# 16-head attention steps: key projection issued ahead of the first pair's value products, block masks issued ahead of the bf16 copies

## The chip, the cores and the metric

The kernel runs on one core of one Trainium2 chip (trn2). The metric is the device time of one launch in microseconds; lower is better. Before the change the median of three runs is 3088.06 us (3066.25 to 3092.61).

## The reference, cut to what matters

The program is a stack of four layers on x (8 batches of 256 tokens, width 128). Each layer adds a gated attention block and a gated feed-forward block. The change lies in the feed-forward block of layer 0, which is itself an attention of 16 heads of 64 whose values and outputs are picked per token from 8 experts:

```python
    def _L0_ffn_ref(x, Wq, Wk, Wv, Ws, Wd, Wo):     # called with _layernorm(x)
        H, DH, E, K = (16, 64, 8, 2)
        q = jnp.einsum('btc,hdc->bhtd', x, Wq)
        k = jnp.einsum('btc,hdc->bhtd', x, Wk)
        ...                                          # v: two of 8 experts per token and head
        scores = jnp.einsum('bhid,bhjd->bhij', q * scale, k)
        probs = jax.nn.softmax(scores, axis=-1)
        attn = jnp.einsum('bhij,bhjd->bihd', probs, v)
        gate_o = jnp.einsum('btc,hec->bthe', x, Wd)
        _, sel_o = jax.lax.top_k(gate_o, K)
        mask_o = jax.nn.one_hot(sel_o, E, dtype=x.dtype).sum(axis=3)
        res = jnp.einsum('bthe,bthd,efd->bthf', mask_o, attn, Wo)
        return res.sum(axis=2)
```

## The kernel before, in words

The stages of the network run one after the other. All five engines have their own instruction list in program order, written by hand; they meet only at counting semaphores (the names in `done[...]`). The stage of the change is a loop over s = -2 .. 40 that calls `heads_pe`, `heads_act`, `heads_dve` and `heads_pool` (lines 752 to 956) on TensorE, ScalarE, VectorE and GpSimd. A step s with 0 <= s < 32 ("own") does four of the 16 heads of one batch (s // 4 is the batch, s % 4 the group of heads), as two pairs j = 0, 1. It is software-pipelined: in step s the queries and keys of step s + 2 are projected, the scores of step s + 1 are made once to find their row maxima, and the scores of step s are made again, transposed, for the exponential.

On TensorE a step issues, in this order:

- L806: the row maxima `negM` are transposed into the PSUM bank `misc`. It waits for `cr_k_ready`, the ScalarE copy of the projected keys (L882), since that copy reads the same bank.
- L798, `values(2s-1)`: the value products of the second pair of the step before. One PSUM bank, `values`, holds them, so each waits for `ex_normed`, the end of VectorE's division of the pair in front (L904 reciprocal, L907 product: "the norm").
- in s % 4 == 0 from s = 12 on, L817, the output projection of a finished batch.
- L830, from s = 8 on: 16 small products per step that gather the picked experts of step s - 8, with the block masks as moving operand, into `misc`. It waits for `l0f_maskblocks` (GpSimd) and `ex_shift_ready` (VectorE's copy of the transposed maxima out of `misc`, L911).
- L768 and L781/L785: scores of the next step, first pair; transposed scores of this step, first pair. L781 waits for `ex_shift_ready` too.
- L846: projection of the queries of step s + 2 into `misc`; ScalarE copies them out (L877, `cr_q_ready`).
- L768, L781/L785: the second pairs.
- L798, `values(2s)`; then L856: projection of the keys of step s + 2 into `misc`; ScalarE copies them out (L882, `cr_k_ready`).

VectorE in a step: L911 (`shift`, the copy of the maxima), the norm of pair 2s - 1, the maxima of the next scores (L894), the norm of pair 2s, and in the steps with s % 4 of 0 or 1 one round of the top-2 selection (`top2`, L1792 to L1798 or L1800, six instructions) for the output masks. L911 of the next step stands behind that round.

GpSimd in a step: L941 and L943, copies of the new queries and keys to bf16 (each waits for its ScalarE copy), then L953 twice: the block masks of step s - 7, which TensorE reads in the step after. They wait for `by_head`, loaded by DMA (L349), every second step.

ScalarE in a step: L872 (result of L830), exponentials of pair 2s (L867), L877, exponentials of pair 2s + 1 (L867), L882.

Of the kernel before, what the change touches and what calls it, by code (L numbers as in the profile page):

```python
# [20 lines left out]
B, S, D, P = 8, 256, 128, 128  # L21
# [56 lines left out]
def program(nc, x_in, ctx_in, gp_in, mask_in, maskT_in, weights_in, consts_in, causal_in, sel_in, experts_in, out):  # L78
# [4 lines left out]
    with scope:  # L83
# [8 lines left out]
        def w(name, rows=P):  # L92
            a, n = WC[name]
            return W[0:rows, a:a + n] if a < n_kept else late[0:rows, a - n_kept:a - n_kept + n]

        def c(name, rows=P):
            a, n = CC[name]
            return C[0:rows, a:a + n]
# [73 lines left out]
        qk64 = [qk[:, 0:4, :], qk[:, 4:8, :], qk_third[:, :, :]]  # L172
        qk64_bf = [qk_bf[:, 4 * i:4 * i + 4, :] for i in range(2)]
# [76 lines left out]
        def columns_of(T, b):  # L250
            return T[:, b * S:(b + 1) * S]
# [16 lines left out]
        def some(n):  # L268

            return not isinstance(n, int) or n > 0  # L270
# [481 lines left out]
        def heads_pe(pe, s):  # L752
# [3 lines left out]
            ep, own, nx, n2 = (0 <= s + d < 4 * B for d in (-1, 0, 1, 2))  # L756
# [15 lines left out]
            def turned(j):  # L772
                if some(2 * s + j - 1):
                    pe.wait_ge(done["ex_exped"], 2 * s + j - 1)
                if j == 0:
                    pe.wait_ge(done["ex_shift_ready"], s + 1)
                    pe.wait_ge(done["cr_k_ready"], s + 1)
                for t in range(NT):
                    for i in range(2):
                        rows = slice(64 * i, 64 * i + 64)  # L780
                        pe.matmul(bank[2 * j + i][:, t * S:(t + 1) * S], qk64[s % 3][rows, 2 + t, j * P:(j + 1) * P], qk64[s % 3][rows, j, :], start=t == 0, stop=False)  # L781
                for t in range(NT):
                    for i in range(2):
                        r = strip(2 * j + i)
                        mm = pe.matmul(bank[2 * j + i][:, t * S:(t + 1) * S], row_of[r, 0, :], shift[r, 0, :], start=False, stop=t == NT - 1)  # L785
                mm.then_inc(done["ex_scoredT"], 1)

            def values(n):
                b, h = n // 8, n % 8 * 2
                pe.wait_ge(done["ex_exped"], n + 1)  # L790
                if n % 8 == 0:
                    pe.wait_ge(done[f"l0f_v_loaded{b % 2}"], 16 * (b // 2 + 1))
                if some(n):
                    pe.wait_ge(done["ex_normed"], n)
                for t in range(NT):
                    for i in range(2):
                        for k in range(NT):
                            mm = pe.matmul(VO[:, (2 * t + i) * 65:(2 * t + i + 1) * 65], PX[:, n % 4 * 2 + i, k * S + t * P:k * S + (t + 1) * P],  # L798
                                           V65[b % 2][:, k, h + i, :], start=k == 0, stop=k == NT - 1)
                mm.then_inc(done["ex_valued"], 1)  # L800
# [48 lines left out]
                score_pair(1)  # L849
            if own:  # L850
                turned(1)
                values(2 * s)
            if n2:
                pe.wait_ge(done["cr_q_ready"], s + 3)
                for j in range(2):
                    mm = pe.matmul(MISC[:, j * S:(j + 1) * S], w("l0_wk")[:, (2 * c4 + j) * P:(2 * c4 + j + 1) * P], columns_of(yT_all, b), start=True, stop=True)  # L856
                mm.then_inc(done["ex_qk_projected"], 1)

        def heads_act(act, s):
            ep, own, nx, n2 = (0 <= s + d < 4 * B for d in (-1, 0, 1, 2))  # L860
            g = s - 8

            def exps(n):
                act.wait_ge(done["ex_scoredT"], n + 1)
                if some(n - 3):
                    act.wait_ge(done["ex_valued"], n - 3)
                act.activation(PX[:, n % 4 * 2:n % 4 * 2 + 2, :], ST[n % 2][:, :, :], ACT.Exp, scale=0.125).then_inc(done["ex_exped"], 1)  # L867

            if 0 <= g < 4 * B:
                act.wait_ge(done["l0f_g"], g + 1)  # L870
                c4 = g % 4
                act.activation(G_turned[:, :, 64 * c4:64 * c4 + 64], MISC[:, 0:S].rearrange("p (n q) -> p q n", q=4), ACT.Copy).then_inc(done["l0f_gT"], 1)  # L872
            if own:
                exps(2 * s)
            if n2:
                act.wait_ge(done["ex_q_projected"], s + 3)
                act.activation(qk64[(s + 2) % 3][:, 0:2, :], MISC[:, :].rearrange("p (g s) -> p g s", g=2), ACT.Copy).then_inc(done["cr_q_ready"], 1)  # L877
            if own:
                exps(2 * s + 1)
            if n2:  # L880
                act.wait_ge(done["ex_qk_projected"], s + 3)
                act.activation(qk64[(s + 2) % 3][:, 2:4, :].rearrange("p a (g n) -> p a g n", n=16),  # L882
                               MISC[:, :].rearrange("p (g a n) -> p a g n", a=2, n=16), ACT.Copy).then_inc(done["cr_k_ready"], 1)
# [48 lines left out]
                        dve.sem_inc(done["l0f_ocoef"], 1)  # L932

        def heads_pool(pool, s):
            if 0 <= s + 2 < 4 * B:
                v = s + 2
                one = c("ones")[:, 0:1].unsqueeze(2).broadcast_to([P, 2, S])
                pool.wait_ge(done["cr_q_ready"], v + 1)
                if some(4 * (v - 1)):
                    pool.wait_ge(done["ex_scored"], 4 * (v - 1))  # L940
                pool.tensor_tensor(qk64_bf[v % 2][:, 0:2, :], qk64[v % 3][:, 0:2, :], one, ALU.mult)  # L941
                pool.wait_ge(done["cr_k_ready"], v + 1)
                pool.tensor_tensor(qk64_bf[v % 2][:, 2:4, :], qk64[v % 3][:, 2:4, :], one, ALU.mult).then_inc(done["ex_bf_ready"], 1)  # L943
            g = s - 7
            if 0 <= g < 4 * B:
                t = g % 4 // 2
                if g % 2 == 0:
                    pool.wait_ge(done[f"l0f_on_loaded{t}"], 16 * (g // 4 + 1))
                if g >= 2:
                    pool.wait_ge(done["l0f_g"], g - 1)  # L950
                masks = by_head[:, t, g % 2 * 8:g % 2 * 8 + 8, 64:72].rearrange("p g (q a) -> p g a q", a=2)
                for a in range(2):
                    ins = pool.tensor_tensor(block_mask[:, g % 2, :, a, :].rearrange("p g (n q) -> p g n q", q=4),  # L953
                                             masks[:, :, a, :].unsqueeze(2).broadcast_to([P, 8, 8, 4]),
                                             delta8[:, :].unsqueeze(1).unsqueeze(3).broadcast_to([P, 8, 8, 4]), ALU.mult)
                ins.then_inc(done["l0f_maskblocks"], 1)

        def units(n):

            return max(0, min(n, B))  # L960
# [198 lines left out]
        def _(pe):  # L1159
# [110 lines left out]
            for s in range(-2, 4 * B + 9):  # L1270
                heads_pe(pe, s)
# [349 lines left out]
        def _(pool):  # L1621
# [47 lines left out]
            for s in range(-2, 4 * B + 9):  # L1669
                heads_pool(pool, s)  # L1670
# [532 lines left out]
```

## Time and profile before

| what | value |
|---|---|
| runs | 3088.06 us median of 3 (3066.25, 3088.06, 3092.61) |
| profiled execution | 3072.36 us, of which the span of instructions is 3070.6 us |
| granted TensorE clock, mean over the span | 0.896 |
| TensorE busy (matmul / weight load) | 2502.8 us (82%) / 1602.3 us (52%) |
| VectorE, ScalarE, GpSimd busy | 1771.9, 1177.6, 818.2 us |
| the 16-head stage | from about 508 to 925 us of the span |

The span leaves 1.8 us of the execution outside it. The profile gives for each instruction its start, its duration, its engine and line, and in brackets how long its engine was idle before it and whose result ended that. A matmul of fp32 operands appears as two to four records. TensorE's weight loads (PEld) are rows of their own and run beside the matmuls (PE). The granted clock is 1.00 at 2.4 GHz and 0.50 at 1.2 GHz.

### The profile page before, as it was taken

The numbers are of one execution on the slowest core, as the hardware profiler recorded it, in microseconds if no ns is written. First come the engines' busy times: TensorE is split into PE (matmuls) and PEld (weight loads), VectorE is DVE, ScalarE is ACT, GpSimd is POOL, SyncE is SP. The second block draws the span as 40 slices with busy tenths as digits, with TensorE's granted clock in tenths as the row PEclk, the third lists the DMA queues.
The fourth block names the chain that finished last, engine by engine and source line by source line (L and its number), as shares of the span: only waits on it lengthen the run. The fifth ranks groups of instructions, "written<-read, shape, count | busy, mean of one in ns | idle before, by whom it ended". The sixth has DMA issues, their size and how long they took to land.

```text
span 3070.6 us, 63626 instructions
## 1 busy us (share of the span) xinstructions
PE 2502.8 (82%) x26400; PEld 1602.3 (52%) x26400; DVE 1771.9 (58%) x4341; ACT 1177.6 (38%) x1706; POOL 818.2 (27%) x801
## 2 busy tenths in 40 slices
PE   3343466998986996899999999999997787698999
PEld 2222234767774553455555555555554455365776
DVE  2433494544426776677777777777774555564111
ACT  1111133322222332355555555555553423134333
POOL 0111144222224553333333333333331100321000
PEclk7555589999987998899999999999998888798999
DMA  2000043222121010000000000000000000100000
GB/s 102 3 3 3 0 137 140 75 57 86 54 63 33 24 29 4 2 4 2 4 2 4 4 2 4 2 5 2 4 2 1 1 1 8 49 2 1 1 8 7
DMA packets 71393, 72.10 MB, mean 23 GB/s; under 512 B 51024, under 2 KB 64336, under 8 KB 68688
## 3 DMA queue, kind: packets, MB, share of 16 engines
q1 hardware_dynamic: 71120, 68.15, 7.0%
q8 instruction: 209, 3.42, 0.5%
q14 instruction: 64, 0.52, 0.1%
HBM read 43.90 MB, written 24.25 MB: 22 GB/s over the span
## 4 chain that ended last, share of the span: by engine, by line
PE 70%; DVE 14%; issue 6%; POOL 5%; ACT 3%; DMA 1%; SPq 0%; POOLq 0%; DVEq 0%; ACTq 0%; PEldq 0%; another core or an unknown queue 0%
PE turned L476 11%; PE values L454 10%; PE pair L419 5%; PE pair L1441 4%; PE turned L1423 4%; PE misc L548 3%; PE turned L480 2%; PE values L798 2%; PE misc L575 2%; PE turned L781 2%; PE misc L529 2%; PE turned L486 2%; PE misc L512 1%; POOL rstd L1634 1%; PE pair L435 1%
## 5 line engine op out<-in xcount | busy, mean ns | idle before, releaser
L622 DVE TENSOR_REDUCE negM<-pair 128x2 bf16<-128x512 f32 x1152 | 745.3, 692 | 315.5 <-PE pair L419 246.9
L588 ACT ACTIVATE PX<-turned 128x1024 f32<-128x1024 f32 (+1 forms) x640 | 606.6, 999 | 540.3 <-PE turned L480 324.8
L476 PE MATMUL turned<-qk,kf 32*128 32x256 f32 (+1 forms) x5120 | 362.0, 396 | 8.2 <-ACT PX L588 3.2
L454 PE MATMUL values<-PX,values_of_heads 128*32 128x256 f32 (+1 forms) x4608 | 359.6, 385 | 0.3 <-ACT PX L588 0.3
L742 POOL TENSOR_TENSOR qk_bf<-mix,head_mask 128x1024 bf16<-128x1024 f32 x80 | 151.6, 1895 | 490.4 <-ACT mix L597 422.1
L476 PEld LDWEIGHTS turned<-qk,kf 32*128 32x128 f32 x5120 | 236.2, 185 | 83.7 <-issue 45.7
L419 PE MATMUL pair<-kf_bf,qk_bf 32*128 32x256 bf16 x2048 | 228.1, 273 | 8.0 <-DVE negM L622 6.1
L725 POOL TENSOR_TENSOR qk<-mix,head_mask 128x1024 f32<-128x1024 f32 x80 | 154.1, 1927 | 121.2 <-PE turned L480 108.2
L419 PEld LDWEIGHTS pair<-kf_bf,qk_bf 32*128 32x128 bf16 x2048 | 96.6, 93 | 128.5 <-DVE negM L622 67.1
L894 DVE TENSOR_REDUCE negM<-pair 128x2 bf16<-128x512 f32 x128 | 82.8, 692 | 115.0 <-PE pair L768 115.0
L2066 DVE SCALAR_TENSOR_TENSOR V64s<-pair,gates_all,V64s 128x128 f32<-128x128 f32 x128 | 36.1, 345 | 183.3 <-PE pair L1441 183.3
L1613 ACT ACTIVATE PX<-turned,W 128x512 f32<-128x512 f32 x128 | 87.6, 687 | 139.0 <-PE turned L1423 135.6
L454 PEld LDWEIGHTS values<-PX,values_of_heads 128*32 128x32 f32 x4608 | 91.4, 108 | 94.1 <-issue 65.4
L732 POOL TENSOR_TENSOR values_of_heads<-mix,C 128x128 f32<-128x128 f32 x160 | 61.5, 405 | 266.5 <-PE values L454 232.9
L480 PE MATMUL turned<-shift,row_of 32*128 32x256 bf16 (+1 forms) x2560 | 127.8, 266 | 0.0
L1633 POOL TENSOR_SCALAR rstd<-mv 128x16 f32<-128x16 f32 (+2 forms) x26 | 6.3, 243 | 446.9 <-DVE mv L1767 348.2
L1441 PEld LDWEIGHTS pair<-late,PX 128*128 128x128 f32 x1024 | 118.5, 192 | 11.1 <-issue 10.5
L1441 PE MATMUL pair<-late,PX 128*128 128x128 f32 x1024 | 119.8, 275 | 0.0
L1173 PE MATMUL turned<-C,mix 128*128 128x128 f32 x128 | 32.4, 428 | 106.1 <-DVE mix L1772 106.1
L1423 PE MATMUL turned<-on,late 128*128 128x512 f32 x256 | 116.6, 599 | 0.0
L867 ACT ACTIVATE PX<-turned 128x1024 f32<-128x1024 f32 x64 | 65.5, 1023 | 96.3 <-PE turned L785 96.3
L620 DVE TENSOR_REDUCE negM<-pair 128x1 bf16<-128x128 f32 (+1 forms) x256 | 73.9, 353 | 48.2 <-PE pair L435 48.2
(401 smaller groups left out, 4397.1 us busy)
## 6 DMA issues: line engine op xcount, KB each, us to landing
values_of_heads<-relay_on SPq DMA_DIRECT2D x16, 576.0 KB, 4.6
relay_mixed<-mix SPq DMA_DIRECT2D x8, 640.0 KB, 3.0
PX<-relay_mixed SPq DMA_DIRECT2D x8, 640.0 KB, 4.5
relay_on<-late SPq DMA_DIRECT2D x4, 1152.0 KB, 5.2
relay_on<-mix SPq DMA_DIRECT2D x4, 1152.0 KB, 5.2
relay_v<-V64s SPq DMA_DIRECT2D x4, 1040.0 KB, 5.5
relay_v<-late SPq DMA_DIRECT2D x4, 1040.0 KB, 5.7
V64s<-relay_v SPq DMA_DIRECT2D x4, 1040.0 KB, 8.1
```

What stands on the lines that cost most here:

```text
L419: mm = pe.matmul(PAIR[:, i, t * S:(t + 1) * S], qm_bf[v % 2][rows, ORDER[k], t * P:(t + 1) * P], kf_bf[v % 2][rows, :], start=True, stop=True)
L454: mm = pe.matmul(outs[r], V8[:, v % 2, t, 4 * r + ORDER[k], :], source[:, t * S:(t + 1) * S - q0], start=first, stop=last and not A.gp is ...
L476: pe.matmul(outs[t][r], kf[u % 2][strip(r), t * P:(t + 1) * P], qm[u % 2][strip(r), ORDER[k], first[t]:S], start=t == 0, stop=False)
L480: mm = pe.matmul(outs[t][r], row_of[strip(r), ORDER[k], :], shift[strip(r), k // 2, first[t]:S], start=False, stop=A.masks is None and t = ...
L548: mm = pe.matmul(MISC[:, a * S:(a + 1) * S], weight, data, start=True, stop=True)
L588: act.activation(PX[:, slot:slot + 2, 0:cols], ST[half][:, :, 0:cols], ACT.Exp, scale=8 ** -0.5).then_inc(done["ex_exped"], 1)
L622: ins = dve.tensor_reduce(M, PAIR[:, i, :].rearrange("p (t s) -> p t s", t=NT), X_AXIS, ALU.max, negate=True)
L725: pool.tensor_tensor(qm[v % 2], F[:, 0, :].unsqueeze(1).broadcast_to([P, 4, S]), head_mask[:, :].unsqueeze(2).broadcast_to([P, 4, S]), ALU ...
L742: pool.tensor_tensor(qm_bf[v % 2], F[:, 0, :].unsqueeze(1).broadcast_to([P, 4, S]), head_mask[:, :].unsqueeze(2).broadcast_to([P, 4, S]), ...
L1423: pe.matmul(bank[f], w("l3f_w1")[:, (i % E * 4 + f) * P:(i % E * 4 + f + 1) * P], yT_all[:, i // E * 512:(i // E + 1) * 512], start=True, ...
L1441: mm = pe.matmul(bank[4 + k % 2][:, t * P:(t + 1) * P], PX[:, k % 2 * 4 + f, t * P:(t + 1) * P], w("l3f_w2")[:, (k % E * 4 + f) * D:(k % E ...
L1613: act.activation(PX[:, i % 2 * 4 + f, :], bank[f], ACT.Gelu, bias=w("l3f_b1")[:, i % E * 4 + f:i % E * 4 + f + 1]).then_inc(done["l3f_gelu ...
```

## The change

In `heads_pe` the two matmuls of the key projection (L856 before, L855 now) move ahead of `values(2s)`, behind the transposed scores of the second pair. In `heads_pool` the two block-mask instructions (L953 before, L945 now) move ahead of the two bf16 copies. No instruction is added or removed, and no wait is changed.

```diff
@@ heads_pe
             if own:
                 turned(1)
-                values(2 * s)
             if n2:
                 pe.wait_ge(done["cr_q_ready"], s + 3)
                 for j in range(2):
                     mm = pe.matmul(MISC[:, j * S:(j + 1) * S], w("l0_wk")[:, (2 * c4 + j) * P:(2 * c4 + j + 1) * P], columns_of(yT_all, b), start=True, stop=True)
                 mm.then_inc(done["ex_qk_projected"], 1)
+            if own:
+                values(2 * s)
@@ heads_pool
         def heads_pool(pool, s):
-            if 0 <= s + 2 < 4 * B:
-                v = s + 2
-                ...
-                pool.wait_ge(done["cr_q_ready"], v + 1)
-                ...
-                pool.tensor_tensor(qk64_bf[v % 2][:, 0:2, :], qk64[v % 3][:, 0:2, :], one, ALU.mult)
-                pool.wait_ge(done["cr_k_ready"], v + 1)
-                pool.tensor_tensor(qk64_bf[v % 2][:, 2:4, :], qk64[v % 3][:, 2:4, :], one, ALU.mult).then_inc(done["ex_bf_ready"], 1)
             g = s - 7
             if 0 <= g < 4 * B:
                 ...
                 ins.then_inc(done["l0f_maskblocks"], 1)
+            if 0 <= s + 2 < 4 * B:
+                ...
```

TensorE, from the second pair of step 8 to the mask products of step 9, before. L785 ends the transposed scores, L798 are value products, L856 is the key projection, L806 the transposition of the maxima, L830 the mask products:

```order
L785 MATMUL turned<-shift,row_of 128x256 x4
L798 MATMUL values<-late,PX 128x65 [waits ex_normed,ex_exped]
L798 MATMUL values<-late,PX 128x65 x7
L856 MATMUL misc<-on,W 128x256 [waits cr_q_ready]
L856 MATMUL misc<-on,W 128x256
L806 MATMUL misc<-ident_bf,negM 128x128 [waits cr_k_ready,ex_max_taken]
L806 MATMUL misc<-ident_bf,negM 128x128
L798 MATMUL values<-late,PX 128x65 [waits ex_normed,ex_exped]
L798 MATMUL values<-late,PX 128x65 x7
L830 MATMUL misc<-late,values_of_heads 64x32 [waits l0f_gT,ex_shift_ready,l0f_maskblocks]
```

The same place after the change:

```order
L785 MATMUL turned<-shift,row_of 128x256 x4
L855 MATMUL misc<-on,W 128x256 [waits cr_q_ready]
L855 MATMUL misc<-on,W 128x256
L798 MATMUL values<-late,PX 128x65 [waits ex_normed,ex_exped]
L798 MATMUL values<-late,PX 128x65 x7
L806 MATMUL misc<-ident_bf,negM 128x128 [waits cr_k_ready,ex_max_taken]
L806 MATMUL misc<-ident_bf,negM 128x128
L798 MATMUL values<-late,PX 128x65 [waits ex_normed,ex_exped]
L798 MATMUL values<-late,PX 128x65 x7
L830 MATMUL misc<-late,values_of_heads 64x32 [waits l0f_gT,ex_shift_ready,l0f_maskblocks]
```

The key projection now stands in front of the first group of value products; between the two groups of value products only the transposition L806 is left.

GpSimd, two steps of the loop around s = 11, before (L941, L943: bf16 copies of queries and keys; L953: block masks):

```order
L941 TENSOR_TENSOR qk_bf<-qk_third,C 128x512 [waits ex_scored,cr_q_ready]
L943 TENSOR_TENSOR qk_bf<-qk_third,C 128x512 [waits cr_k_ready]
L953 TENSOR_TENSOR late<-values_of_heads,delta 128x8x32 [waits l0f_g,l0f_on_loaded0]
L953 TENSOR_TENSOR late<-values_of_heads,delta 128x8x32
L941 TENSOR_TENSOR qk_bf<-qk,C 128x512 [waits ex_scored,cr_q_ready]
L943 TENSOR_TENSOR qk_bf<-qk,C 128x512 [waits cr_k_ready]
```

And after the change:

```order
L945 TENSOR_TENSOR late<-values_of_heads,delta 128x8x32 [waits l0f_g,l0f_on_loaded0]
L945 TENSOR_TENSOR late<-values_of_heads,delta 128x8x32
L955 TENSOR_TENSOR qk_bf<-qk_third,C 128x512 [waits ex_scored,cr_q_ready]
L957 TENSOR_TENSOR qk_bf<-qk_third,C 128x512 [waits cr_k_ready]
L945 TENSOR_TENSOR late<-values_of_heads,delta 128x8x32 [waits l0f_g]
L945 TENSOR_TENSOR late<-values_of_heads,delta 128x8x32
```

The masks of a step now stand in front of that step's copies instead of behind them. VectorE, ScalarE and the DMA queue keep their order.

## Rows read from the trace of the kernel before

**Rows 1.** The page: the span, and its chain by engine.
```profile
span 3070.6 us, 63626 instructions
...
PE 70%; DVE 14%; issue 6%; POOL 5%; ACT 3%; DMA 1%; SPq 0%; POOLq 0%; DVEq 0%; ACTq 0%; PEldq 0%; another core or an unknown queue 0%
```
**Rows 2.** Busy time of all engines, steps 0 to 7 and steps 8 to 30.
```profile
520.20:598.40 78.20, 71.26 (x576) 53.98 (x576) 42.06 (x94) 25.92 (x32) 17.19 (x17) 1.00 0.15 45
598.40:883.50 285.10, 256.10 (x2510) 201.49 (x2511) 131.30 (x282) 82.15 (x113) 83.00 (x95) 0.94 0.23 68
```
**Rows 3.** Timeline, from step 16 to step 17: start, us, engine, line, work [idle before].
```profile
704.50 0.60 ACT L877 ACTIVATE qk<-misc 128x512 f32<-128x512 f32 x1
...
705.59 0.39 PE L785 MATMUL turned<-shift,row_of 32*128 32x256 bf16 x4
...
705.91 2.00 PE L798 MATMUL values<-V64s,PX 128*128 128x65 f32 x16
706.02 1.02 ACT L867 ACTIVATE PX<-turned 128x1024 f32<-128x1024 f32 x1 [0.92 <-PE turned L785]
...
707.74 1.08 PE L856 MATMUL misc<-on,W 128*128 128x256 f32 x4
707.94 0.18 DVE L904 RECIPROCAL rden<-values 128x4 f32<-128x4 f32 x1 [1.82 <-PE values L798]
708.16 0.42 DVE L907 TENSOR_TENSOR late<-values,rden 128x256 f32<-128x256 f32 x1
...
708.86 0.60 ACT L882 ACTIVATE qk<-misc 128x512 f32<-128x512 f32 x1 [1.82 <-PE misc L856]
...
709.53 1.19 POOL L943 TENSOR_TENSOR qk_bf<-qk,C 128x512 bf16<-128x512 f32 x1 [3.32 <-ACT qk L882]
...
709.60 0.27 PE L806 MATMUL misc<-ident_bf,negM 128*128 128x128 bf16 x2 [0.78 <-ACT qk L882]
...
709.73 1.97 PE L798 MATMUL values<-V64s,PX 128*128 128x65 f32 x16
...
710.69 1.60 POOL L953 TENSOR_TENSOR late<-values_of_heads,delta 128x256 f32<-128x256 f32 x2
711.04 0.75 DVE L1798 SCALAR_TENSOR_TENSOR values_of_heads<-values_of_heads,OT 128x256 f32<-128x256 f32 x1
711.82 0.29 DVE L911 COPY shift<-misc 128x256 bf16<-128x256 bf16 x1
...
712.34 1.58 PE L830 MATMUL misc<-late,values_of_heads 128*64 128x32 f32 x32 [0.65 <-POOL late L953]
```
**Rows 4.** Timeline, from step 0 to step 1, where there are no block masks yet.
```profile
525.33 1.86 PEld L798 LDWEIGHTS values<-V64s,PX 128*128 128x128 f32 x16 [0.21 <-issue]
...
527.37 0.18 DVE L904 RECIPROCAL rden<-values 128x4 f32<-128x4 f32 x1 [1.81 <-PE values L798]
...
530.93 0.29 DVE L911 COPY shift<-misc 128x256 bf16<-128x256 bf16 x1
...
531.29 0.76 PEld L781 LDWEIGHTS turned<-qk 64*128 64x128 f32 x8
```
**Rows 5.** A step without top-2 in front: the mask products of step 11.
```profile
636.48 1.01 PEld L830 LDWEIGHTS misc<-late,values_of_heads 128*64 128x64 f32 x32 [0.27 <-POOL late L953]
```
**Rows 6.** The load of `by_head`: count, KB each, us to landing.
```profile
values_of_heads<-relay_on SPq DMA_DIRECT2D x16, 576.0 KB, 4.6
```
**Rows 7.** TensorE in single steps (L806 to L806): us, PE busy, granted clock.
```profile
621.10:634.30 13.20, 11.77 (x107) 0.87 0.00 1
...
722.70:734.30 11.60, 10.15 (x106) 1.00 0.01 2
...
860.20:873.30 13.10, 11.70 (x106) 0.87 0.20 46
```
**Rows 8.** Two VectorE lines of the stage: duration ns min/median/max.
```profile
L907 DVE TENSOR_TENSOR late<-values,rden x32: 424/424/426, 527.6 to 849.1; 128x256 f32<-128x256 f32 x32
...
L1798 DVE SCALAR_TENSOR_TENSOR values_of_heads<-values_of_heads,OT x8: 424/746/748, 530.5 to 861.6; 128x256 f32<-128x256 f32 x8
```

More of the change, by code:

```diff
@@ L934, in heads_pool @@
         def heads_pool(pool, s):
-            if 0 <= s + 2 < 4 * B:
-                v = s + 2
-                one = c("ones")[:, 0:1].unsqueeze(2).broadcast_to([P, 2, S])
-                pool.wait_ge(done["cr_q_ready"], v + 1)
-                if some(4 * (v - 1)):
-                    pool.wait_ge(done["ex_scored"], 4 * (v - 1))
-                pool.tensor_tensor(qk64_bf[v % 2][:, 0:2, :], qk64[v % 3][:, 0:2, :], one, ALU.mult)
-                pool.wait_ge(done["cr_k_ready"], v + 1)
-                pool.tensor_tensor(qk64_bf[v % 2][:, 2:4, :], qk64[v % 3][:, 2:4, :], one, ALU.mult).then_inc(done["ex_bf_ready"], 1)
             g = s - 7
@@ L956, in heads_pool @@
                 ins.then_inc(done["l0f_maskblocks"], 1)
+            if 0 <= s + 2 < 4 * B:
+                v = s + 2
+                one = c("ones")[:, 0:1].unsqueeze(2).broadcast_to([P, 2, S])
+                pool.wait_ge(done["cr_q_ready"], v + 1)
+                if some(4 * (v - 1)):
+                    pool.wait_ge(done["ex_scored"], 4 * (v - 1))
+                pool.tensor_tensor(qk64_bf[v % 2][:, 0:2, :], qk64[v % 3][:, 0:2, :], one, ALU.mult)
+                pool.wait_ge(done["cr_k_ready"], v + 1)
+                pool.tensor_tensor(qk64_bf[v % 2][:, 2:4, :], qk64[v % 3][:, 2:4, :], one, ALU.mult).then_inc(done["ex_bf_ready"], 1)
         def units(n):
```

## The prediction, made before the changed kernel ran

> **What bounds the kernel now.** I read the page first: TensorE carries 70% of the chain that ended last, so in most stages a wait of TensorE is paid in full [rows 1]. Then the windows of the stage that the change touches. Steps 0 to 30 of the 16-head loop fill 363 us of the 3070.6; TensorE is busy 91% in steps 0 to 7 and 90% in steps 8 to 30, every other engine at most half, and the granted clock is 1.00 in the first part and 0.94 in the second [rows 2]. So TensorE is the bound, with idle spots that come back in each step. Then the timeline from one step to the next, which shows the spots [rows 3]. The first: L806 is 0.78 us late because it waits for ScalarE's copy of the keys, L882. The second: L830 is 0.65 us late because GpSimd made the block masks (L953) behind the bf16 copy L943. The change aims at these two. What the reader is to see is who stands right behind the two releasers: VectorE finished the norm (L904, L907) at 708.58, and the shift copy L911 at 711.82 + 0.29 = 712.11, only 0.23 us before L830 started. VectorE is nearly as late as GpSimd.
>
> **The key projection moved.** All times from T = 705.91, the moment TensorE has issued the transposed scores of the second pair (L785) and is free for what follows.
>
> The projection itself: it waits for `cr_q_ready`, which L877 gives at 704.50 + 0.60 = 705.10, 0.8 us before T, so it starts at T [rows 3]. It takes 1.08 us, and ScalarE is busy with its exponentials until 707.04 = T + 1.13, so L882 runs from about T + 1.2 to T + 1.8, and L943 ends near T + 2.9. Both are off TensorE's path then; L806 no longer waits for L882.
>
> The value products start 1.08 us later and end at T + 3.08 instead of T + 2.00. Now the norm: L904 starts 0.03 us behind the last product and L907 ends 0.64 us after that start [rows 3]. With the products 1.08 later the norm ends at T + 3.11 + 0.64 = T + 3.75. The second group of value products must wait for it, since one bank holds them. A release by VectorE takes 0.07 us (L911 ends at 531.22, the load of L781 starts at 531.29 [rows 4]), so they start at T + 3.82. Before they started at 709.73 = T + 3.82. The 0.78 us is not gained: the wait for ScalarE is replaced by a wait for the norm that ends at the same moment. L806 (0.27 us) runs inside it. This holds in all 30 steps that project keys (0 to 29), with or without a top-2 round: 0.0 us, at most 0.1 us each either way, since two releases of about 0.1 us are exchanged.
>
> The top-2 steps are worse. In s % 4 = 0 and 1 (16 of the 30 steps) VectorE does a round of top-2 between the norm and L911 of the next step. From L904's start to L911's start takes 3.56 us without block masks beside it [rows 4] and 711.82 - 707.94 = 3.88 us with them [rows 3]. The whole row of VectorE instructions starts 1.08 us later now, so:
>
> - steps 0, 1, 4, 5 (no block masks): L781 started at 531.29, 0.07 us behind L911, 5.96 us after T = 525.33 [rows 4]; it was bound by the shift copy already. The whole delay is paid, nearly 1.06 us: 4 x 1.06 = 4.2 us.
> - steps 8, 9, 12, 13 .. 28, 29 (12 steps): L830 started at T + 6.43 [rows 3]. Now L911 starts at T + 3.11 + 3.56 = T + 6.67, ends at T + 6.96, and L830 follows at T + 7.03: 0.6 us later, 12 x 0.6 = 7.2 us. I take 3.56, not 3.88, because the masks move away from L1798: it took 0.42 us alone and 0.75 beside L953 [rows 8]. If another of the six is stretched in its place, it is 0.93 us, 11.2 us in all; if releases are quicker by 0.1, 6 us.
>
> **The block masks moved.** GpSimd made them behind L943. Now those of a step follow L943 of the step before, end near T + 2.9 + 1.3 = T + 4.2, and are read one step later: the wait of L830 for GpSimd is gone everywhere. In top-2 steps the shift copy replaces it (above). In the others it was short: 0.27 us at the weight load, about 0.1 of it real, as value products end at that time anyway [rows 5]; 6 such steps give back 0.6 us, at most 1.6. Queued behind the masks are now the bf16 copies. Masks wait for `by_head`, whose load takes 4.6 us [rows 6] and is issued about one and a half steps (15 us) before the masks are asked for in the new order, and the copies have 3 us and more before L768 reads them. No cost; if that cover were gone, L768 would be late by up to 4.6 us in every second step. The order of SP's queue is unchanged.
>
> The Trainium skill (GPSIMD Engine Reference, Specifications) says that GpSimd shares its SBUF interfaces with VectorE and that the two collide when VectorE reads two SBUF inputs. The trace agrees for L1798. L907 has one input in PSUM, so by this rule the norm keeps its 0.42 us although the masks now run beside it; without the rule one would add 0.33 us in 23 steps, 7.6 us.
>
> **The clock.** In the windows of steps 8 to 30 seven steps that do full work hold a stretch at 1.2 GHz (mean 0.76 to 0.87), the first and the last of them shown beside a clean one [rows 7]. They take 13.1 to 14.7 us where their like take 11.6 (one 12.6 against 11.1): 13.8 us lost in all, 2.0 each. Six of the seven are among the 11 full ones that follow a top-2 step, where TensorE idles 0.78 + 0.65 us before the small products of L830; one among 11 others; none in steps 0 to 7. After the change the idle time there is about 0.4 + 1.2 us, in one stretch right ahead of L830, so I expect more falls: two or three more of the 11, none or one in the early steps: 3 x 2.0 = 6 us. Bounds: all seven go (-13.8), or all 11 fall and the four early ones too (9 x 2.0 = +18).
>
> The sum: 4.2 + 7.2 - 0.6 + 6 = +17 us. Against the profiled execution: 3072.4 + 17 = 3089. That execution lies 16 us below the median of the runs, and the runs themselves spread over 26 us. I put the base at the mean of all four, 3080, and predict 3097 us.
>
> **Rivals.**
> 1. *The clock gives back more than VectorE takes: not slower.* Place: the steps after top-2. TensorE's pauses, two of 0.78 and 0.65 us, become one short and one long; in the 14 other steps one is shortened. If the clock fell because two pauses lay close together, all seven falls go: 11 - 13.8 = -3 us, 3077. It decides from six falls fewer on. For it: none of the steps 0 to 7, with about one pause, fell. Against it: total idle time grows.
> 2. *The clock falls in every step behind top-2*: 11 + 18 = +29 us, 3109. For it: longer pause ahead of L830. Against: 6 of 11 fell before, so where the pause lies in time matters too. On this side stands the skill's TensorE: Matmul & The Clock Gate, "A second HAM failure mode": brief idling between groups of matmuls makes the clock swing between its levels. The seven falls here, with no pause over 0.8 us, agree.
> 3. *Masks beside the norm stretch L907* from 0.42 to 0.75 us in 23 steps, which both groups of products then wait for: +7.6 more, 3105. Against it: L907 is 424 to 426 ns in all its rows [rows 8].
> 4. *The change does what it aims at*: both waits go and nothing takes their place: 30 x 0.78 + 12 x 0.65 = 31 us, with the clock 45: 3035 to 3049. Only if the second value products could start before the norm; the code forbids it.
>
> **How the numbers follow.** Forecast 0.50, rival 1 0.15, rival 2 0.20, rival 3 0.11, rival 4 0.04. A measurement of this kernel tells about 1% (31 us) from no change. Faster by over 1%: rival 4, 0.04. Slower by over 1%: half of rival 2 and the upper ends of the forecast and of rival 3, 0.20. Within 1%: 0.76. The range 3072 to 3126 takes in rival 1 and rival 2 with the spread of the runs (13 us either way) and leaves out 2 in 10.
>
> **What would show it.** In the changed profile: L806 waits for nothing; the second L798 of a boundary waits about 0.5 us for DVE L907; L830 in steps 9, 10, 13, 14 .. waits for DVE L911, over 1 us; L953's successor L945 is waited for by nobody; clean steps behind top-2 take 12.2 us (11.6 now) and 11.0 in the early steps (10.0 now), the others stay at 11.1 and 9.8. Wrong would be: second value products that start before T + 3.7, L911 that starts no later than before, or a stage that gets shorter at the same clock.

## The result, and the profile after

The changed kernel takes 3096.9 us (median of 20 runs, 3081.4 to 3117.7); the kernel before, timed beside it, 3068.9 us (20 runs, 3056.9 to 3092.6). The ratio is 1.0074, with a 95% interval of 1.005 to 1.0097: slower, by 15 to 30 us. The first three runs of the kernel before lay high; over 20 runs its median is 19 us lower than the one shown ahead of the prediction.

The profiled execution took 3096.55 us. First the page: the span, and the chain by engine, which answer to [rows 1].

```profile
span 3094.8 us, 63626 instructions
...
PE 74%; DVE 15%; issue 4%; POOL 3%; ACT 3%; DMA 1%; SPq 0%; POOLq 0%; DVEq 0%; ACTq 0%; PEldq 0%; another core or an unknown queue 0%
```

GpSimd's share of the chain fell from 5 to 3%, TensorE's and VectorE's rose. The span is 24.2 us longer. From here on a step is measured on TensorE from the end of one second pair of scores (the start of its L785) to the next, since L806 has changed its place in the step. The 31 steps from the second pair of step 0 to that of step 31 take 384.1 us where they took 367.5: 16.6 of the 24.2 us. Another 0.9 come ahead of them and 6.7 behind, in stages that the change leaves alone. The stretch behind step 31 lasted 2172 to 2191 us in the profiles of this study, whatever the kernel, so the 6.7 us tell nothing.

The whole stretch, before and then after (the first row is of the kernel before; columns as in [rows 2]: length, busy time of PE, PEld, DVE, ACT, POOL, granted clock, DMA share, GB/s):

```profile
525.00:892.00 367.00, 331.12 (x3124) 258.93 (x3122) 172.44 (x377) 107.86 (x145) 100.04 (x112) 0.95 0.22 64
```

```profile
525.00:892.00 367.00, 328.63 (x2965) 261.36 (x2961) 156.80 (x361) 104.10 (x140) 90.65 (x108) 0.91 0.21 62
```

The granted clock fell from 0.95 to 0.91. TensorE was hardly idler: in the same 367 us it was busy 2.5 us less (331.1 and 328.6), but got through fewer matmul records (3124 and 2965). The place of [rows 3] in the changed kernel, one step later (step 17 to step 18, a timeline). The first two rows are of one step earlier: the block masks that the last row reads, and the L830 of step 17, which ran at the full clock:

```profile
718.68 1.24 POOL L945 TENSOR_TENSOR late<-values_of_heads,delta 128x256 f32<-128x256 f32 x2
...
722.46 1.12 PE L830 MATMUL misc<-late,values_of_heads 128*64 128x32 f32 x32 [0.96 <-issue]
...
727.28 0.39 PE L785 MATMUL turned<-shift,row_of 32*128 32x256 bf16 x4
...
727.61 1.13 PE L855 MATMUL misc<-on,W 128*128 128x256 f32 x4
...
728.36 1.97 PEld L798 LDWEIGHTS values<-V64s,PX 128*128 128x128 f32 x16
728.57 1.90 PE L798 MATMUL values<-V64s,PX 128*128 128x65 f32 x16
728.77 0.60 ACT L883 ACTIVATE qk<-misc 128x512 f32<-128x512 f32 x1
729.45 1.04 POOL L957 TENSOR_TENSOR qk_bf<-qk,C 128x512 bf16<-128x512 f32 x1 [1.53 <-ACT qk L883]
...
730.30 0.28 PE L806 MATMUL misc<-ident_bf,negM 128*128 128x128 bf16 x2
730.44 1.24 POOL L945 TENSOR_TENSOR late<-values_of_heads,delta 128x256 f32<-128x256 f32 x2
730.50 0.18 DVE L905 RECIPROCAL rden<-values 128x4 f32<-128x4 f32 x1 [2.68 <-PE values L798]
730.72 0.42 DVE L908 TENSOR_TENSOR late<-values,rden 128x256 f32<-128x256 f32 x1
...
731.29 1.97 PE L798 MATMUL values<-V64s,PX 128*128 128x65 f32 x16 [0.71 <-DVE late L908]
...
732.91 0.42 DVE L1797 TENSOR_TENSOR values_of_heads<-values_of_heads,t2s 128x256 f32<-128x256 f32 x1
...
733.94 0.29 DVE L912 COPY shift<-misc 128x256 bf16<-128x256 bf16 x1
...
734.33 1.92 PE L830 MATMUL misc<-late,values_of_heads 128*64 128x32 f32 x32 [1.07 <-issue]
```

Most pieces stand near where the prediction put them. L806 waits for nothing. The second value products wait 0.71 us for the norm (L908). The masks that L830 reads are made a step ahead now: L945 ended at 718.68 + 1.24 = 719.92, 14.4 us before L830 starts (the L945 at 730.44 makes those of the next step). L830 stands idle for 1.07 us and starts 0.10 us behind the end of the shift copy (733.94 + 0.29 = 734.23); the view calls this "issue", since the wait for several semaphores is not traced back to L912, but the masks, its other releaser, were long ready. What I had too small is in the last row: L830 takes 1.92 us instead of 1.12, because the clock fell to 1.2 GHz there. Falls like this one make most of the 16.6 us.

The table sets apart the lengths without and with a fall. "Clean" is the length that a kind of step has again and again at a clock of 1.00 (where a kind never came clean in the kernel itself, the length is taken from runs below with filler: from e4 and e8 for the changed kernel behind top-2's second round, step 30 among them, and from e3 for steps 30 and 31 of the kernel before).

| kind of step (top-2 round in front) | how many | clean before, us | clean after, us |
|---|---|---|---|
| no masks, behind round 1 / 2 | 2 / 2 | 9.95 / 10.06 | 10.55 / 10.66 |
| no masks, behind no round | 3 | 9.81 | 9.68 |
| masks, behind round 1 | 6 | 11.58 | 11.76 |
| masks, behind round 2 | 5 | 11.58 | 11.87 |
| masks, behind no round | 6 | 11.06 | 10.73 |
| masks and output projection | 5 | 13.44 | 13.31 |
| steps 30 and 31 | 1 / 1 | 10.86 / 8.55 | 11.16 / 8.55 |
| sum of steps 1 to 31 | 31 | 349.8 | 352.0 |
| measured | | 367.5 | 384.1 |
| lost at 1.2 GHz | | 17.7 | 32.1 |

So 2.2 us are direct and 14.4 us are clock. Nine of the 31 steps were over a microsecond longer than clean before, fifteen after, and step 20 held a fall that lasted longer and cost 4.4 us:

```profile
718.50:730.30 11.80, 10.12 (x108) 8.13 (x108) 6.49 (x15) 3.63 (x5) 3.31 (x5) 1.00 0.23 51
752.70:770.40 17.70, 16.32 (x126) 13.71 (x125) 4.45 (x11) 3.63 (x5) 3.24 (x5) 0.71 0.36 128
862.90:876.20 13.30, 11.92 (x124) 9.88 (x123) 4.48 (x11) 3.63 (x5) 3.27 (x5) 1.00 0.23 91
```

The first row is a clean step of 11.8 us. The second and third are two steps of one kind (20 and 28), 17.7 and 13.3 us long, at a clock of 0.71 and 1.00.

Where the falls lie: of the 16 steps behind a top-2 round 7 fell before and 11 after; of the 15 others 2 before (19, 31) and 4 after (7, 20, 23, 24). The four cost 10.7 us, the two 4.1, so 6.6 of the 14.4 us came in steps whose own pauses did not grow: step 7 idles 0.71 us where it idled 0.78.

### The profile page after: what moved, and what is told of

It is laid out like the page before. It is cut to its first block, busy times and chain, and to the rows that moved or that the text cites. A ratio compares the mean times of both kernels' runs of the same rounds, so it can differ in the third digit from the quotient of the medians.

```text
span 3094.8 us, 63626 instructions
## 1 busy us (share of the span) xinstructions
PE 2523.6 (82%) x26400; PEld 1623.1 (52%) x26400; DVE 1763.5 (57%) x4341; ACT 1178.3 (38%) x1706; POOL 811.4 (26%) x801
## 4 chain that ended last, share of the span: by engine, by line
PE 74%; DVE 15%; issue 4%; POOL 3%; ACT 3%; DMA 1%; SPq 0%; POOLq 0%; DVEq 0%; ACTq 0%; PEldq 0%; another core or an unknown queue 0%
PE turned L476 11%; PE values L454 10%; PE pair L419 5%; PE values L798 4%; PE pair L1442 4%; PE turned L1424 4%; PE misc L548 3%; PE turned L781 2%; PE turned L480 2%; PE misc L575 2%; PE misc L529 2%; PE turned L486 2%; POOL rstd L1635 1%; PE misc L512 1%; PE pair L435 1%
```

## The experiments

Two questions: which half of the change makes the loss, and whether the clock follows TensorE's pauses. The numbers behind "Measured" are ratios: the time of the run over that of the kernel before, timed beside it on the same chip, with the 95% interval. 0.1% is 3 us. Counts of falls and lengths of steps come from one profile of each kernel. In the kernels with filler, the extra matmuls compute nothing that is used; all else is computed as before in every run.

**e1: TensorE's part alone; e2: GpSimd's part alone.** e1 keeps `heads_pool` of the kernel before, e2 its `heads_pe`.

```diff
 heads_pe in e1 (as in the changed kernel)        heads_pool in e2 (as in the changed kernel)
-                values(2 * s)                    -  bf16 copies, then block masks
             if n2: ... key projection            +  block masks, then bf16 copies
+            if own:
+                values(2 * s)
```

> Only TensorE's part of the change; GpSimd keeps its old order. The changed kernel's stage has 2 us of direct loss by its clean steps (I forecast 11) and about 20 us of 1.2 GHz stretches. Theory A: TensorE's part carries all of it, because with the projection early the bf16 copy L957 is early too and the block masks behind it are ready anyway: +22 us against the kernel before, steps of the same lengths as in the changed kernel (10.73, 11.76, 13.3 us). Rival: the mask order matters (masks later, L830 waits for GpSimd): more than +22 us, and L830 shows waits for POOL.

> Only GpSimd's part of the change; TensorE keeps its old order. L830 then waits for the shift copy of VectorE instead of the masks: 0.2 us earlier in the 12 masked steps behind a top-2 round, 0.1 us in six others: -3 us direct. Theory A (TensorE's part makes the loss): -3 us, clock falls as before, so -10 to +5. Rival (the masks' new place makes the loss): +10 us or more.

Measured: e1 1.0065 (1.0036 to 1.0095), its steps 384.1 us, to 0.1 us the changed kernel's (in part by chance: its falls lie in 14 steps, not all of them the same). e2 0.998 (0.9954 to 1.0006), no difference that can be told from none; its clean steps are 0.02 to 0.2 us shorter than before (11.45, 11.56 and 10.86 us). TensorE's part carries the loss. With the projection early the copy L957 is early too and the masks behind it come in time in either order, so GpSimd's half of the change decides nothing beside the other.

**e3 and e4: both kernels with TensorE's pauses filled.**

```diff
+            def fill(n):
+                for _ in range(n):
+                    pe.matmul(bank[0][:, 0:240], ident_bf[:, :], row_of[:, :, :].rearrange("p a s -> p (a s)")[:, 0:240], start=True, stop=True)
+            behind_top2 = own and s >= 1 and (s - 1) % 4 < 2
...
+            if own and s >= 1:          # e3, ahead of L806; e4: fill(4) behind L806
+                fill(5)
...
+            if behind_top2 and g >= 0:  # ahead of L830; e4: fill(7)
+                fill(4)
...
+            if behind_top2 and g < 0:   # ahead of L781; e4: fill(6)
+                fill(1)
```

> The kernel before with extra bf16 matmuls (240 columns, into a bank that nobody reads at that time) in TensorE's pauses: 5 ahead of L806, 4 ahead of L830 behind a top-2 round, 1 ahead of L781. They compute nothing that is used. Theory A (the 1.2 GHz stretches come from TensorE's pauses): clock 1.00 over steps 0 to 30, clean steps of 11.1, 11.6 and 13.4 us everywhere, -14 us. Rival (the clock falls for another reason, or the filler only costs): clock stays at 0.94, 0 to +5 us.

> The changed kernel with the same filler: 4 behind L806, 7 ahead of L830 behind a top-2 round, 6 ahead of L781 in the early steps. Theory A: clock 1.00, clean steps 10.7, 11.8, 11.8, 13.3 us; the time is the filled kernel before + 2 us, so -12 us against the kernel before. Rival (my forecast's term: VectorE's lateness costs 11 us by itself): the filled kernel before + 11 us, -3 us against the kernel before.

Measured: e3 0.9946 (0.9924 to 0.9968), e4 0.9937 (0.9913 to 0.9961). The clock in the two, first e3, then e4:

```profile
525.00:875.00 350.00, 334.62 (x3325) 264.92 (x3324) 171.96 (x376) 107.55 (x145) 99.57 (x112) 1.00 0.22 66
```

```profile
525.00:875.00 350.00, 333.35 (x3338) 267.24 (x3336) 162.76 (x376) 106.57 (x144) 92.23 (x111) 1.00 0.22 65
```

Not one fall is left in either; every step has its clean length to 0.02 us, but for the early ones behind top-2, where filler adds 0.15 to 0.31 us in e3 and up to 0.05 in e4. The steps sum to 350.8 and 352.1 us. So the falls go when the pauses are filled, and then no difference between the two kernels can be told: the interval of each holds the other's ratio, where without filler they are 0.7% apart. The loss of the change is nearly all the clock's, and the direct term is the 1 to 2 us of the steps, not the 11 that I had forecast.

**e7 and e8: one pause filled at a time,** in the changed kernel. e7 is e4 with only `fill(4)` behind L806, e8 is e4 with only those ahead of L830 and L781.

> The changed kernel with filler in one pause only: 4 matmuls behind L806, in the wait for the norm. Theory A (the long pause ahead of L830 and L781 behind top-2 makes the falls): most falls stay, +10 us or more against the kernel before. Rival (the norm's pause decides): the falls go, -12 us.

> The changed kernel with filler in the other pause only: 7 matmuls ahead of L830, 6 ahead of L781, behind top-2. Theory A: most falls go, -8 to -12 us against the kernel before. Rival: they stay, +10 us or more.

Measured: e7 0.9983 (0.9955 to 1.001), e8 0.9992 (0.9965 to 1.0018). The clock, e7 first:

```profile
527.00:884.00 357.00, 329.14 (x3239) 263.57 (x3239) 162.78 (x376) 106.96 (x145) 92.60 (x111) 0.98 0.22 64
```

```profile
526.00:882.00 356.00, 326.98 (x3224) 262.10 (x3224) 162.84 (x376) 107.69 (x145) 92.71 (x111) 0.98 0.22 66
```

Four steps of e7 and two of e8 still hold a fall, against fifteen. My expectation for e7 was wrong: with the norm's pause cut to 0.3 us, the long pause ahead of L830 makes few falls. That for e8 was right in the falls and not in the time, which is near the kernel before's instead of 8 to 12 us below it. By these times either filler alone takes back 0.8 to 0.9% and both together 1.4%, so to shorten one pause helps most but is not enough.

**e5 and e6: VectorE's top-2 round ahead of the norm.** The idea was to take the shift copy's lateness away.

```diff
@@ heads_dve, e5
             if own:
-                norm(2 * s)
                 if s % 4 < 2:
                     ... top2 ...
+                norm(2 * s)
@@ heads_pe, e6, besides
+            if nx:
+                score_pair(0)
             if ep:
                 values(2 * s - 1)
...
-            if nx:
-                score_pair(0)
             if own:
                 turned(0)
```

> The changed kernel with VectorE's top-2 round moved ahead of the norm of pair 2s, into VectorE's wait for the value products (2.7 to 3.1 us idle, the round takes 2.7). Nothing stands between the norm and the shift copy L911 then. Theory A (the shift copy behind the top-2 round holds L830, and that long pause makes the clock fall): steps behind top-2 shrink from 11.8 to 10.7 and from 10.6 to 9.7 us, the falls go but for a few, steps 0 to 30 take about 336 us (367 in the kernel before): -25 to -30 us against the kernel before. Rival (the falls come from the wait for the norm, which all steps have): shorter clean steps but as many falls: about -5 us.

> As e5, and the scores of the next step's first pair (L768) moved between L806 and the value products, into TensorE's wait for the norm (0.7 us). Theory A: 0.35 us less in each of 31 steps (10.4, 9.3 and 13.0 us), and a shorter pause: -35 to -40 us against the kernel before. Rival (the scores there make the row maxima or the norm late): the same as e5 or slower.

Measured: e5 1.0142 (1.0082 to 1.0202), e6 1.0104 (1.0075 to 1.0133), the two slowest of all, 44 and 32 us above the kernel before. The round no longer fits into VectorE's idle time, because it now meets GpSimd (a timeline of e5, behind a top-2 step):

```profile
617.31 1.04 POOL L957 TENSOR_TENSOR qk_bf<-qk,C 128x512 bf16<-128x512 f32 x1 [1.53 <-ACT qk L883]
617.42 1.22 DVE L1797 TENSOR_TENSOR values_of_heads<-values_of_heads,t2s 128x256 f32<-128x256 f32 x1
...
618.31 1.61 POOL L945 TENSOR_TENSOR late<-values_of_heads,delta 128x256 f32<-128x256 f32 x2
618.67 0.75 DVE L1799 SCALAR_TENSOR_TENSOR values_of_heads<-values_of_heads,OT 128x256 f32<-128x256 f32 x1
...
620.24 1.97 PE L798 MATMUL values<-V64s,PX 128*128 128x65 f32 x16 [1.79 <-DVE late L908]
622.14 1.78 PE L830 MATMUL misc<-late,values_of_heads 128*64 128x32 f32 x32
```

L1797 takes 1.22 us instead of 0.42, L1799 0.75 instead of 0.42. The norm comes late and TensorE waits 1.79 us for it, in one piece. L830 follows at once, and at 1.2 GHz (1.78 us): in e5 11 of the 12 masked steps behind a round hold a fall (9 in the changed kernel), and two of the four without masks. Neither theory had this; both had the round as free. But the run says that one pause of 1.8 us does what two of 0.7 and 1.0 to 1.1 us do, and that the pause ahead of L830 is not needed for it. e6 shows besides what moving L768 is worth: 0.13 us per clean step (10.60 against 10.73), not 0.35, since its matmuls mostly ran beside those of L781.

**e10, e11, e12: the round behind the shift copy.** In e10 neither the norm that TensorE waits for nor the shift copy has the round in front of it.

```diff
@@ heads_dve, e10
             if own:
                 dve.wait_ge(done["ex_max_turned"], s + 1)
                 dve.tensor_copy(shift[:, 0, :], ...).then_inc(done["ex_shift_ready"], 1)
+            if own and ep:
+                if (s - 1) % 4 < 2:
+                    ... top2, rounds=((s - 1) % 4,) ...
             if ep:
                 norm(2 * s - 1)
...
             if own:
                 norm(2 * s)
-                if s % 4 < 2:
-                    ... top2, rounds=(s % 4,) ...
```

e11 adds `fill(4)` behind L806. e12 is e11 with L768 moved as in e6 and `fill(2)`.

> The changed kernel with VectorE's top-2 round moved one place back: behind the shift copy L911 of the next step and ahead of the norm of pair 2s - 1. Neither the norm that TensorE waits for nor the shift copy has the round in front of it. Theory A (two pauses per step make the falls: the norm's, 0.7 us, and the one ahead of L830 behind a top-2 round; the second goes): clean steps of 10.7 us in the masked part, 13.3 where s % 4 = 0 and 9.7 in the early steps, few falls; steps 0 to 30 about 336 us against 367.5 before: -25 to -32 us. Rival (the round now delays the norm of pair 2s - 1 and the row maxima, so TensorE waits further on): steps of 11 us or more behind top-2, 0 to -10 us.

> e10 with 4 filler matmuls in the wait for the norm. Theory A: clock 1.00 over steps 0 to 30 and the clean steps of e10 everywhere, 336 us: -32 us against the kernel before, as e10 or up to 6 us better where falls were left. Rival: no difference from e10.

> e11 with the scores of the next step's first pair (L768) also moved into the wait for the norm, and 2 filler matmuls instead of 4. In e6 that took 0.13 us off each clean step: 30 x 0.13 = 4 us less than e11 (332 us). Rival: L768 there makes a new wait further on and nothing is gained.

Measured: e10 0.9959 (0.9937 to 0.9981), e11 0.9914 (0.9881 to 0.9947), e12 0.9905 (0.9874 to 0.9936). The clean steps are those expected: 10.73 us in all masked steps without projection, 13.31 with it, 9.68 to 9.91 early. But e10 still had seven falls in its profile (353.9 us), so it gained 13 us and not the 25 to 32 expected. In all seven steps the 0.71 us for the norm is TensorE's only pause over 0.15 us. So a pause of 0.7 us in each step can still let the clock fall. With the filler no fall is left and the steps take 336.0 us (e12: 332.7; by their times e11 and e12 can't be told apart). The clock of e10 and of e11:

```profile
523.00:876.00 353.00, 326.85 (x3118) 261.40 (x3117) 162.40 (x376) 107.74 (x145) 92.67 (x112) 0.94 0.23 66
```

```profile
527.00:862.00 335.00, 321.49 (x3240) 258.65 (x3238) 162.38 (x376) 107.23 (x145) 92.62 (x111) 1.00 0.23 68
```

e11 and e12 beat the kernel before by 16 to 39 us in their intervals, and the changed kernel by about 50 to 60 us by the medians. They keep the change, add one move on VectorE and give TensorE something to do while it waits.

## Why the prediction was right, and where it was not

The direction and the time came out (3097 us forecast, 3096.9 measured), but so close a hit is luck, twice over. I put the base at 3080 us and the change at +17; over 20 runs the base is 3069 and the change, by its ratio, +15 to +30 (+23 at its middle). And within the +17, which the stage itself met (+16.6), two terms were mis-sized in opposite ways: 11 us direct where it was 2.2, and 6 us of clock where it was 14.4.

- **The projection moved, the norm takes the wait over: right.** I forecast L806 without a wait, and the second products starting 3.82 us after T. They start 731.29 - 727.61 = 3.68 us after, and the steps behind no round shrink by as much, 0.13 us (9.68 for 9.81). I had named a start before T + 3.7 as a sign of being wrong; it is 0.02 us inside that, but what it was to show, products that do not wait for the norm, did not happen: they wait 0.71 us for L908. The 0.78 us was not gained.
- **The shift copy takes over at L830: right in kind, too large in size.** I forecast +0.6 us in 12 steps and +1.06 in 4. Measured: +0.18 to +0.30, and +0.60. Two inputs of the term were wrong. First, the product group behind the projection ends only 0.87 us later, not 1.08: from L785 to the reciprocal it is 3.22 us (727.28 to 730.50), it was 2.35 (705.59 to 707.94 [rows 3]). The weight loads of L798 start 0.21 us ahead of their matmuls, beside the projection. Second, I carried the top-2 round over at 3.56 us. In both kernels it holds an instruction (L1796, now L1797) that took 0.69 us with the end of the bf16 copy beside it, and takes 0.42 alone; the copy is gone from there now. In an early step of the changed kernel the reciprocal starts at 529.11 and the shift copy at 532.39, 3.28 us later.
- **The masks: the gain was larger.** The steps behind no round went from 11.06 to 10.73, a gain of 0.33 in each of six, and 0.13 in the five with an output projection; I had taken 0.6 us for all together. Of the 0.33, 0.13 is from the earlier products, and 0.20 is the masks' (e2, which moves them alone, has 10.86), where I had counted only 0.1.
- Direct together: +2.2 us, not +11.
- **The clock: right in kind, too small.** I took three more falls, 6 us; it was six more steps with a fall and some longer falls, 14.4 us in the profiled execution. In the 11 full steps behind a round I had the count: two or three more than six, and it was eight. What I had at almost nothing were the early steps (three of seven fell; I allowed one) and the steps behind no round. I also had the pauses wrong: not 0.4 + 1.2 us in one stretch, but 0.71 us, 2.0 us of products, then 0.96 to 1.08 us; and at L781 of the early steps behind a round a new one of 0.54 to 0.71 us.
- **Rival 2** (0.20; the clock falls in every step behind top-2) came nearer to the clock's size (+18) but not to its pattern: 11 of the 16 steps behind a round fell, and a third of the time lost at 1.2 GHz lies in steps behind none.
- **Rival 1** (two pauses close together make the falls; if one shrinks, they go) has support in e7 and e8, where to shorten one pause took most falls away. But the change did not shrink one, it kept the first and lengthened the second; and two pauses are not necessary, since one of 1.8 us (e5) or of 0.7 us (e10) let the clock fall too.
- **Rival 3** (masks stretch the norm): no; L908 took 0.42 us with L945 beside it. The Trainium skill (GPSIMD Engine Reference, Specifications) names VectorE instructions with two SBUF inputs among those that collide with GpSimd. The trace agrees: L908 has one input in PSUM and was not stretched. The same rule named the cost that I did not work out: L1796 and L943 collided before, and that stretch vanished.
- **Rival 4**: no; e1 and the timeline show the wait for the norm in every step.
- **Two statements around the sum were off** without touching it: VectorE is busy 54% in steps 0 to 7 (42.06 of 78.20 us [rows 2]), not at most half, and a range that starts at 3072 takes in rival 1 (3077) but not its spread of 13 us.

Open: why a given pair of pauses lets the clock fall in one step and not in the next of the same kind, whose clean length is the same to 0.02 us, and why steps with one pause of 0.7 us fall at all. Something outside the step's own times may decide; no run here varied it, so the cause stays open.

## What to carry to other kernels

A reorder that swaps one wait for another of the same length can still cost time, because, as here, TensorE's clock can go with its pauses: look at the granted clock of single steps, compare steps of a kind, and count the slow ones, before and after. If they follow the pauses, first take away what makes the pauses (here one move on VectorE, behind the copy that TensorE waits for), then fill the rest with matmuls that nobody reads; that is cheap to try and separates the direct cost of a change from the clock's. And when a group of VectorE instructions is carried over to another place, look at what GpSimd does beside it there: the same instruction took 0.42, 0.69 or 1.22 us here.

## What the runs showed of the hardware that I had not expected

- Filler of 240 columns in bf16, 4 to 11 of them a step, kept the granted clock at 1.00 over 335 to 350 us (e3, e4, e11), and took 0.5% off the time of the kernel before (e3).
- Two pauses of 0.71 and 1.07 us, 2.0 us apart, or one of 1.79 us, can be enough for a fall to 1.2 GHz, which costs 1.5 to 4.4 us; one of 0.7 us in a step is less often (seven steps of 31 in e10).
- A VectorE `tensor_tensor` of two SBUF inputs (one of them broadcast) beside GpSimd's copy to bf16: 0.42 us alone, 0.69 us with the last 0.4 us of the copy beside it (L1796 before), 1.22 us with 0.9 us of it (L1797 in e5). The copy took 1.04 to 1.19 us.
- The time of the stages that the change leaves alone varied by 19 us from profile to profile (2172 to 2191 us), more than any direct effect in this study.
